# A two-layer graph network on one core: two operands of VectorE moved to a PSUM bank, one bank of window sums in place of two

## The chip, the cores and the metric

The kernel runs on one core of a Trainium2 chip. The metric is the device time of one execution in microseconds (us). Engines are named as in the profile: PE is TensorE, DVE is VectorE, ACT is ScalarE, POOL is GpSimd and SP is SyncE, which here only issues DMAs.

## The reference

A graph of 12,500 nodes with 64 features and 400,000 edges with 32 features, sorted by destination node, goes through two layers. Each layer normalises its input, applies a ReLU and adds its result to that input. The change touches the first layer alone.

```python
def _L0_gnn_ref(node_features, edge_index, edge_features, W1, b1, g1, be1, W2, b2, Wu, bu, gn, bn):
    src_idx, tgt_idx = (edge_index[0], edge_index[1])
    src_feats = node_features[src_idx]
    h = jnp.concatenate([src_feats, edge_features], axis=-1)
    h = jax.nn.silu(_layernorm(h @ W1 + b1, g1, be1))
    messages = jax.nn.silu(h @ W2 + b2)
    agg = jax.ops.segment_sum(messages, tgt_idx, num_segments=N)
    combined = jnp.concatenate([agg, node_features], axis=-1)
    updated = jax.nn.silu(combined @ Wu + bu)
    return _layernorm(updated, gn, bn)
...
h = jnp.maximum(_layernorm(x, axis=-1), 0.0)
x = x + _L0_gnn_ref(h, edge_index, edge_attr_32, ...)
h = jnp.maximum(_layernorm(x, axis=-1), 0.0)
x = x + _L1_gnn_ref(h, edge_index, ...)   # sum over edges, then two matrix products
```

## The kernel before

The product of the source features with their half of W1 is made once per node and stored in device memory, so that an edge only has to fetch a row of it. Then the first layer's edge stage runs over 391 blocks of 1024 edges; a block is 8 columns of 128 edges (`BC` = 8), and four blocks (`UN` = 4, four buffers of most kinds) make a round. For each block:

- GpSimd fetches the rows of the source nodes with eight indirect DMAs (L725, "gathers" below), one for each column. Ahead of a block's gathers it waits on `g_z`, until VectorE has used the rows of the block four back (`AHEAD` = 4), and once a round on `g_idx`, until the indices of the round are copied.
- SyncE loads the edge features (L786) as soon as the edge products of the block four back are done.
- TensorE multiplies the edge features with their half of W1 (edge products, L738); VectorE adds the gathered rows to that out of PSUM, which gives z (L1018, semaphore `g_z`).
- Once a round ScalarE squares the z of four blocks (L959) and VectorE sums the squares (L1000) and takes inverse roots of them in 12 small steps (`rstd_step`, L274 to L283) on a 128x32 tile in `st`. The normalised block is z times its inverse roots (L1041).
- TensorE transposes it (L745), ScalarE makes the hidden layer (L973), TensorE the second products (L751), ScalarE the messages by feature (L761), TensorE turns them back (L756) and ScalarE copies them to SBUF as messages (L765).
- VectorE makes one-hots (L777): each edge's number in a window of `WIN` = 40 nodes is compared with the numbers 0 to 39 in `winf`. TensorE multiplies messages with one-hots (window sums, L770) into one of two PSUM banks, `ag[0]` and `ag[1]`, by turns. VectorE adds the two halves of that bank to the node sums `cT` (L810 and L814; the second one signals `g_add`).

The whole stage is written out by Python without a loop on the chip. Every engine has its own order, given by a function `step` for the block numbers it works on: in step j TensorE makes the window sums of block j - 14, the edge products of block j + 1, the transposes of j - 8, the back transposes of j - 12 and the second products of j - 10, in that order. VectorE makes z of block j, the normalised block j - 6, the one-hots of j - 12 and the additions of j - 15, with the chain of inverse roots spread over two steps of each round. Engines meet only by semaphores: one counter for each kind of result, and `wait(engine, counter, number)` ahead of its use. PSUM has eight banks; the window sums held banks 6 and 7.

The kernel has a second path for graphs whose edges don't fit the windows, behind a flag. It isn't taken here.

## Time and profile before

| | |
|---|---|
| median of 3 runs | 6729.33 us (6721.15 to 6786.16) |
| the profiled execution | 6730.64 us, span 6728.9 us |
| instructions | 74,878 |
| busy share of the span | PE 54%, PEld 43%, DVE 37%, ACT 31%, POOL 62% |
| granted TensorE clock, mean | 0.728 |

The span is the stretch from the first to the last instruction that the profiler saw on the core; the execution's own time is 1.7 us more. PE is matmuls, PEld the loading of their weights, which overlaps with them. Busy shares are means over stages that differ: of the page's 40 slices of the span, the 2nd to the 28th are the edge stage of the first layer, and the last twelve are mostly the second layer. A row of a time line has the start in us, the duration in us, the engine, the line in the kernel, the operation, output and inputs, their shapes (partitions x elements) and, in brackets, how long the engine was idle before it and what ended that ("issue": nothing that the profile shows; "remote": a semaphore whose setter the profile doesn't show beside it). Consecutive rows of an engine may overlap, since the next instruction starts while the last writes of the one before it are still on their way.

### The profile page before, as it was taken

To read this page: it belongs to the slowest core of one execution; us is meant where nothing else is said; L and a number is where in the kernel's file an instruction comes from. 1 tells how busy PE (TensorE), PEld (TensorE's weight loads), DVE (VectorE), ACT (ScalarE), POOL (GpSimd) and SP (SyncE) were. 2 spreads that over 40 slices of the span, in tenths; PEclk is the share of its full clock that TensorE was granted. 3 is DMA by queue.
4 is the path that set the end of the run, shared out by engine and by line. 5 is a ranking of instruction groups with operands and counts; after the bars stand their busy time and mean duration, and the time that the engine had idled before them with its cause. 6 is when DMAs were issued, how large, how long until landed. Compare 5 with 4: busy or idle time off the path is not lost. (4 is left out here: it accounts for less than half of the span.)

```text
span 6728.9 us, 74878 instructions
## 1 busy us (share of the span) xinstructions
PE 3657.5 (54%) x23503; PEld 2891.1 (43%) x23503; DVE 2521.0 (37%) x5224; ACT 2066.1 (31%) x2933; POOL 4185.8 (62%) x4140
## 2 busy tenths in 40 slices
PE   6334444444444444444444444444657888888887
PEld 5223333323333323233223332333447777777775
DVE  6222222222222223222222222222475666666663
ACT  2012212212122212212122221221345565665654
POOL 3766666666666666666666666666356566565661
PEclk9566666666666666666666666666658999999999
DMA  3111111111111111111111111111120000000001
GB/s 88 43 31 34 34 35 34 34 33 34 34 34 35 34 34 35 34 34 34 34 34 34 34 34 34 35 33 35 26 45 18 17 18 18 17 18 17 18 18 42
DMA packets 266211, 216.80 MB, mean 32 GB/s; under 512 B 148754, under 2 KB 199186, under 8 KB 265490
## 3 DMA queue, kind: packets, MB, share of 16 engines
q0 software_dynamic: 130048, 133.43, 10.5%
q1 hardware_dynamic: 135954, 80.85, 4.3%
q8 instruction: 98, 1.61, 0.1%
q14 instruction: 111, 0.91, 0.0%
HBM read 199.59 MB, written 14.40 MB: 32 GB/s over the span
## 5 line engine op out<-in xcount | busy, mean ns | idle before, releaser
L725 POOL DMA_INDIRECT gat<-layer_rows,idx x3992 | 4003.0, 1003 | 2160.4 <-issue 1553.4
L1018 DVE TENSOR_TENSOR edge_buffers<-ps,gat 128x512 f32<-128x512 f32 x391 | 270.4, 692 | 3243.7 <-remote 2901.2
L756 PE MATMUL ps<-ident,node_buffers 128*128 128x128 f32 x1564 | 322.2, 344 | 1753.4 <-issue 1148.5
L1577 ACT ACTIVATE node_buffers<-ps 125x800 bf16<-125x800 f32 x1152 | 948.9, 838 | 645.8 <-PE ps L1628 519.7
L973 ACT ACTIVATE edge_buffers<-ps,gcol 128x512 f32<-128x512 f32 x391 | 304.9, 780 | 2601.3 <-remote 1826.2
L756 PEld LDWEIGHTS ps<-ident,node_buffers 128*128 128x128 f32 x1564 | 227.6, 176 | 1841.0 <-issue 1840.9
L1607 PE MATMUL ps<-edge_buffers,node_buffers 125*128 125x192 bf16 x7200 | 806.5, 255 | 1.2 <-issue 0.7
L1628 PE MATMUL ps<-node_buffers 128*128 128x200 bf16 x4608 | 643.4, 264 | 288.0 <-ACT node_buffers L1577 147.7
L751 PE MATMUL ps<-edge_buffers,w2d 128*128 128x512 f32 x782 | 575.5, 828 | 335.1 <-ACT node_buffers L761 297.8
L1607 PEld LDWEIGHTS ps<-edge_buffers,node_buffers 125*128 125x128 bf16 x7200 | 701.1, 142 | 15.1 <-issue 13.5
L770 PEld LDWEIGHTS ps<-one_hots,edge_buffers 128*128 128x128 f32 x3128 | 555.7, 251 | 300.2 <-issue 260.1
L738 PE MATMUL ps<-w1e,edge_buffers 128*128 128x256 f32 x1564 | 528.4, 457 | 191.5 <-issue 118.5
L1684 DVE TENSOR_TENSOR node_buffers<-iol,node_buffers 128x1024 bf16<-128x1024 bf16 x576 | 398.1, 691 | 583.6 <-PE ps L1628 482.5
L1628 PEld LDWEIGHTS ps<-node_buffers 128*128 128x128 bf16 x4608 | 413.2, 102 | 366.8 <-issue 244.0
L1686 DVE TENSOR_TENSOR node_buffers<-ioh,node_buffers 128x1600 bf16<-128x1600 bf16 x576 | 567.9, 986 | 0.0
L770 PE MATMUL ps<-one_hots,edge_buffers 128*128 128x80 f32 x3128 | 528.5, 328 | 6.2 <-DVE cT L814 3.9
L745 PE MATMUL ps<-ident,node_buffers 128*128 128x128 f32 x1564 | 317.2, 302 | 323.2 <-issue 321.4
L738 PEld LDWEIGHTS ps<-w1e,edge_buffers 128*128 128x128 f32 x1564 | 329.6, 234 | 199.8 <-issue 164.1
L745 PEld LDWEIGHTS ps<-ident,node_buffers 128*128 128x128 f32 x1564 | 218.0, 153 | 458.5 <-issue 427.6
L765 ACT ACTIVATE edge_buffers<-ps 128x512 f32<-128x512 f32 x391 | 231.8, 593 | 551.4 <-remote 487.4
L761 ACT ACTIVATE node_buffers<-ps,b2col 128x512 f32<-128x512 f32 x391 | 269.2, 688 | 421.9 <-remote 286.8
L751 PEld LDWEIGHTS ps<-edge_buffers,w2d 128*128 128x128 f32 x782 | 158.4, 252 | 371.8 <-issue 371.6
(186 smaller groups left out, 3002.7 us busy)
## 6 DMA issues: line engine op xcount, KB each, us to landing
gat<-layer_rows,idx POOLq DMA_INDIRECT x3992
edge_buffers<-in_edge_quads SPq DMA_DIRECT2D x391, 128.0 KB
node_buffers<-in_x SPq DMA_DIRECT2D x5, 625.0 KB
layer_rows<-node_buffers SPq DMA_DIRECT2D x25, 125.0 KB
residual_rows<-node_buffers SPq DMA_DIRECT2D x5, 625.0 KB
layer_rows<-node_buffers SPq DMA_DIRECT2D x5, 625.0 KB
node_buffers<-residual_rows SPq DMA_DIRECT2D x5, 625.0 KB
out<-node_buffers SPq DMA_DIRECT2D x25, 125.0 KB
```

Source lines behind the costliest of these rows:

```text
L725: pool.indirect_dma_start(out=gat[:, j, c, :], out_offset=None, in_=table[:, :], in_offset=bass.IndirectOffsetOnAxis(ap=idx[:, half, j, c: ...
L738: mm = pe.matmul(o[:, k * 4 * F:(k + 1) * 4 * F], ea[:, j, k, :], w1e[:, :], start=True, stop=True)
L745: mm = pe.transpose(o[:, k * 128:(k + 1) * 128], zn[:, j, 2 * k:2 * k + 2, :].rearrange("p c f -> p (c f)"), ident[:, :])
L751: return pe.matmul(mp[0][:, 0:PAIRS * 128], w2d[:, :], hT[:, j, :], start=True, stop=True)
L756: mm = pe.transpose(mp[1][:, k * 128:(k + 1) * 128], msgT[:, half, k * 128:(k + 1) * 128], ident[:, :])
L770: mm = pe.matmul(to[:, 0:2 * WIN], rows_of[:, 2 * k:2 * k + 2, :].rearrange("p c f -> p (c f)"), oh[:, j, 2 * k:2 * k + 2, :].rearrange("p ...
L973: a.activation(hT[:, s, :], tp[(j - HID) % 2][:, 0:PAIRS * 128], ACT.Silu, bias=gcol[:, 1:2], scale=gcol[:, 0:1]).then_inc(g_h, 1)
L1577: a.activation(cnt[0:TP, s, ch * 8 * T:(ch + 1) * 8 * T].rearrange("p (b k) -> p b k", b=2), built[ch % 2][0:TP, :, :], ACT.Copy).then_inc ...
L1607: mm = pe.matmul(wide, cnt[0:TP, s, t:t + (GW - 1) * T + 1:T], hparts[:, t, :, :].rearrange("p k f -> p (k f)"), start=(t == 0), stop=(t = ...
L1628: mm = pe.matmul(built[ch % 2][:, i // 2, (i % 2) * 2 * T:(i % 2 + 1) * 2 * T], ohl[:, ch // 2 % 2, k // 2, :, k % 2], ohk[:, ch // 2 % 2, ...
L1684: v.tensor_tensor(ohl[:, g % 2, :, :, :], iol[:, :, :].unsqueeze(1).broadcast_to([128, GP // 2, 128, 2]), spread(keyl, d, g, 128), ALU.is_ ...
L1686: v.tensor_tensor(ohk[:, g % 2, :, :, :], ioh[:, :, :].unsqueeze(1).broadcast_to([128, GP // 2, 2 * T, 2]), spread(keyh, d, g, 2 * T), ALU ...
```

## The change

Bank 7 of PSUM is no longer used for window sums. It holds two things in its place:

- `numbers`, a copy of the 40 numbers of `winf`, made once by VectorE at the start of the stage, with a new semaphore `g_num`. The one-hots read it from there, and each waits on `g_num` beside the wait that it had.
- `inverse`, 32 elements per partition, written by the last of the 12 steps of the inverse roots in place of `st`. The normalised blocks are multiplied by it from there.

So L777 and L1041, which had both inputs in SBUF, now have one of two in PSUM. All window sums go to `ag[0]` (bank 6). The window sums of a block therefore wait until the additions of the block just before it are done (`g_add` at n, where n - 1 stood). Nothing is changed on GpSimd, ScalarE and SyncE, and no instruction of TensorE is moved.

```diff
-        def rstd_step(v, k, total, y, t):
+        def rstd_step(v, k, total, y, t, result=None):
...
-            return v.scalar_tensor_tensor(y, t, 1.5, y, ALU.add, ALU.mult)
+            return v.scalar_tensor_tensor(y if result is None or k + 1 < RSTD else result, t, 1.5, y, ALU.add, ALU.mult)
...
-        def one_hot(v, j, rel):
+        numbers = ps[:, 7, 0:WIN]
+        inverse = ps[:, 7, 64:64 + UN * BC]
-            return v.tensor_tensor(oh[:, j, :, :], per_tile(winf[:, :], BC), bcast(rel, WIN), ALU.is_equal)
+        def one_hot(v, j, rel, of=None):
+            return v.tensor_tensor(oh[:, j, :, :], per_tile(winf[:, :] if of is None else of, BC), bcast(rel, WIN), ALU.is_equal)
...
+        g_num = sem("l0_numbers_ready")
...
-                        wait(pe, g_add, n + 1 - 2)
-                        window_sums(pe, s, msg[:, s, :, :], ag[(j - WSUM) % 2]).then_inc(g_sum, 1)
+                        wait(pe, g_add, n)
+                        window_sums(pe, s, msg[:, s, :, :], ag[0]).then_inc(g_sum, 1)
...
-                        rstd_step(v, k, st[:, 0, :], st[:, 1, :], st[:, 2, :]).then_inc(g_ra, 1)
+                        rstd_step(v, k, st[:, 0, :], st[:, 1, :], st[:, 2, :], inverse).then_inc(g_ra, 1)
...
-                        of = ag[(j - WADD) % 2]
                         to = window_of(v, n)
-                        add_even(v, to, of).then_inc(g_even, 1)
+                        add_even(v, to, ag[0]).then_inc(g_even, 1)
                         wait(v, g_even, n + 1)
-                        add_odd(v, to, of).then_inc(g_add, 1)
+                        add_odd(v, to, ag[0]).then_inc(g_add, 1)
...
-                                        bcast(st[:, 1, s * BC:(s + 1) * BC], F), ALU.mult).then_inc(g_n, 1)
+                                        bcast(inverse[:, s * BC:(s + 1) * BC], F), ALU.mult).then_inc(g_n, 1)
...
                         wait(v, g_sum, n + 1 - UN)
-                        one_hot(v, s, block_of(rel_all, n)).then_inc(g_oh, 1)
+                        wait(v, g_num, 1)
+                        one_hot(v, s, block_of(rel_all, n), numbers).then_inc(g_oh, 1)
...
                 with v.If(flagged(v) == 0):
+                    v.tensor_copy(numbers, winf[:, :]).then_inc(g_num, 1)
                     rounds(step, WADD)
```

The lines move by three or four in the changed kernel: z is L1022, the normalised block L1044, the one-hot L780, the reduction of the squares L1004, the additions L813 and L817.

On VectorE, one step near the start of the stage, before the change (`edge_buffers` is z, `node_buffers` the normalised block, `st` the squares' sums and inverse roots, `ps` PSUM, `gat` the gathered rows, `rel_all` the edges' numbers in their windows, `cT` the node sums; the names behind "waits" are semaphores):

```order
L1018 TENSOR_TENSOR edge_buffers<-ps,gat 128x512 [waits l0_z_normalised,rows_gathered0,l0_edge_products]
L1041 TENSOR_TENSOR node_buffers<-edge_buffers,st 128x512 [waits l0_z_transposed]
L777 TENSOR_TENSOR one_hots<-winf,rel_all 128x320 [waits l0_window_summed]
L805 TENSOR_LOAD base_int [waits l0_sums_added,l0_window_summed]
L805 ISA x2
L810 ISA
L810 TENSOR_TENSOR cT<-cT,ps 64x40
L814 TENSOR_TENSOR cT<-cT,ps 64x40 [waits l0_even_sums_added]
```

And the same step in the changed kernel:

```order
L1022 TENSOR_TENSOR edge_buffers<-ps,gat 128x512 [waits l0_z_normalised,rows_gathered0,l0_edge_products]
L1044 TENSOR_TENSOR node_buffers<-edge_buffers,ps 128x512 [waits l0_z_transposed]
L780 TENSOR_TENSOR one_hots<-ps,rel_all 128x320 [waits l0_numbers_ready,l0_window_summed]
L808 TENSOR_LOAD base_int [waits l0_sums_added,l0_window_summed]
L808 ISA x2
L813 ISA
L813 TENSOR_TENSOR cT<-cT,ps 64x40
L817 TENSOR_TENSOR cT<-cT,ps 64x40 [waits l0_even_sums_added]
```

The order is the same; the second operand of two instructions is in `ps`, and the one-hot has a wait more.

On TensorE, the second window sums of the stage and what is queued behind them, before the change (`w1e` is the edge features' half of W1, `w2d` is W2, `ident` the identity for transposes):

```order
L770 MATMUL ps<-one_hots,edge_buffers 128x80 [waits l0_one_hot_ready,l0_messages_ready]
L770 MATMUL ps<-one_hots,edge_buffers 128x80 x3
L738 MATMUL ps<-w1e,edge_buffers 128x256 [waits l0_z_ready,l0_edges_loaded0]
L738 MATMUL ps<-w1e,edge_buffers 128x256
L745 MATMUL ps<-ident,node_buffers 128x128 [waits l0_hidden_ready,l0_z_normalised]
L745 MATMUL ps<-ident,node_buffers 128x128 x3
L756 MATMUL ps<-ident,node_buffers 128x128 [waits l0_messages_ready,l0_messages_by_feature]
L756 MATMUL ps<-ident,node_buffers 128x128 x3
L751 MATMUL ps<-edge_buffers,w2d 128x512 [waits l0_messages_by_feature,l0_hidden_ready]
```

And in the changed kernel:

```order
L770 MATMUL ps<-one_hots,edge_buffers 128x80 [waits l0_sums_added,l0_one_hot_ready,l0_messages_ready]
L770 MATMUL ps<-one_hots,edge_buffers 128x80 x3
L738 MATMUL ps<-w1e,edge_buffers 128x256 [waits l0_z_ready,l0_edges_loaded0]
L738 MATMUL ps<-w1e,edge_buffers 128x256
L745 MATMUL ps<-ident,node_buffers 128x128 [waits l0_hidden_ready,l0_z_normalised]
L745 MATMUL ps<-ident,node_buffers 128x128 x3
L756 MATMUL ps<-ident,node_buffers 128x128 [waits l0_messages_ready,l0_messages_by_feature]
L756 MATMUL ps<-ident,node_buffers 128x128 x3
L751 MATMUL ps<-edge_buffers,w2d 128x512 [waits l0_messages_by_feature,l0_hidden_ready]
```

Here the second window sums already wait for additions, those of the first block; before, the third did, for the same ones.

## Rows read from the trace of the kernel before

**Rows 1.** The edge stage: stretch, us, busy (count) per engine, clock, DMA share, GB/s.

```profile
core 0: us, PE busy (x) PEld busy (x) DVE busy (x) ACT busy (x) POOL busy (x), PEclk, DMA share, GB/s
199.60:4757.10 4557.50, 1954.66 (x8323) 1403.27 (x8324) 1201.03 (x3140) 918.91 (x1323) 3019.60 (x3128) 0.65 0.16 34
```

**Rows 2.** GpSimd's gathers in that stage: busy us, mean ns, idle us before, releasers.

```profile
L725 POOL DMA_INDIRECT gat<-layer_rows,idx x3128 | 3019.6, 965 | 1544.4 <-issue 1346.1 <-DVE edge_buffers L1018 154.8 <-ACT idx L801 43.6
```

**Rows 3.** Time line of GpSimd around one of its stops in mid-stage.

```profile
2524.53 0.94 POOL L725 DMA_INDIRECT gat<-layer_rows,idx  x1 [0.30 <-issue]
2531.95 1.05 POOL L725 DMA_INDIRECT gat<-layer_rows,idx  x1 [6.48 <-issue]
2533.30 1.35 POOL L725 DMA_INDIRECT gat<-layer_rows,idx  x1 [0.30 <-issue]
...
2536.21 0.95 POOL L725 DMA_INDIRECT gat<-layer_rows,idx  x1 [0.30 <-issue]
```

**Rows 4.** Time lines of TensorE and VectorE around the same stop.

```profile
2496.40 1.07 PE L738 MATMUL ps<-w1e,edge_buffers 128*128 128x256 f32 x4
...
2530.49 0.69 DVE L1018 TENSOR_TENSOR edge_buffers<-ps,gat 128x512 f32<-128x512 f32 x1 [28.17 <-remote]
...
2531.70 0.48 DVE L777 TENSOR_TENSOR one_hots<-winf,rel_all 128x320 f32<-128x320 bf16 x1
...
2532.31 0.20 DVE L814 TENSOR_TENSOR cT<-cT,ps 64x40 f32 x1
2532.54 0.69 DVE L1018 TENSOR_TENSOR edge_buffers<-ps,gat 128x512 f32<-128x512 f32 x1
2533.15 0.68 DVE L1041 TENSOR_TENSOR node_buffers<-edge_buffers,st 128x512 f32<-128x512 f32 x1
...
2537.49 0.20 DVE L814 TENSOR_TENSOR cT<-cT,ps 64x40 f32 x1
...
2537.80 0.69 DVE L1018 TENSOR_TENSOR edge_buffers<-ps,gat 128x512 f32<-128x512 f32 x1
...
2547.64 0.69 DVE L1018 TENSOR_TENSOR edge_buffers<-ps,gat 128x512 f32<-128x512 f32 x1 [5.05 <-remote]
```

**Rows 5.** Time lines at the start of the stage: first block's last gather, first z.

```profile
208.62 0.94 POOL L725 DMA_INDIRECT gat<-layer_rows,idx  x1 [0.31 <-issue]
...
211.16 0.69 DVE L1018 TENSOR_TENSOR edge_buffers<-ps,gat 128x512 f32<-128x512 f32 x1 [13.83 <-DMA gat<-layer_rows,idx]
```

**Rows 6.** GpSimd in five rounds, from restart to restart: three of four blocks, one of three, one of five.

```profile
2905.40:2952.12 46.72, 30.73 (x32) 0.68 0.16 33
2952.12:2998.74 46.62, 30.72 (x33) 0.65 0.16 34
2998.74:3045.46 46.72, 31.06 (x32) 0.65 0.16 34
3513.49:3548.86 35.37, 23.02 (x24) 0.69 0.15 33
1960.48:2018.55 58.07, 38.80 (x41) 0.65 0.16 34
```

**Rows 7.** Three groups of VectorE in the stage.

```profile
L1018 DVE TENSOR_TENSOR edge_buffers<-ps,gat 128x512 f32<-128x512 f32 x391 | 270.4, 692 | 3243.7 <-remote 2901.2 <-PE ps L738 207.1 <-DMA gat<-layer_rows,idx 85.9
L1041 DVE TENSOR_TENSOR node_buffers<-edge_buffers,st 128x512 f32<-128x512 f32 x391 | 267.3, 684 | 3.5 <-issue 0.2
...
L777 DVE TENSOR_TENSOR one_hots<-winf,rel_all 128x320 f32<-128x320 bf16 x390 | 189.1, 485 | 0.0
```

**Rows 8.** Time line of TensorE behind the same restart.

```profile
2534.55 1.83 PE L770 MATMUL ps<-one_hots,edge_buffers 128*128 128x80 f32 x8
2536.17 1.53 PE L738 MATMUL ps<-w1e,edge_buffers 128*128 128x256 f32 x4
...
2540.12 1.07 PE L738 MATMUL ps<-w1e,edge_buffers 128*128 128x256 f32 x4
```

**Rows 9.** Time line of GpSimd: first gathers of the second and the fourth block after that restart.

```profile
2542.45 0.96 POOL L725 DMA_INDIRECT gat<-layer_rows,idx  x1 [0.30 <-issue]
...
2562.54 0.94 POOL L725 DMA_INDIRECT gat<-layer_rows,idx  x1 [0.30 <-issue]
```

## The prediction

> **What bounds the kernel now.** I read the views in this order: busy times of the whole first-layer stage, then GpSimd's gathers in it, then one restart of GpSimd in order of time, then whole rounds beside each other. The change touches only that stage, 4557.5 us from the first gather to the last [rows 1]. No engine fills it: GpSimd is busy 3019.6 us, TensorE 1954.7, VectorE 1201.0. GpSimd's idle 1544.4 us is of two kinds [rows 2]. Between gathers it is 0.30 us each, 3128 times, some 938 us. The other 606 us stand in lumps: after every fourth block or so GpSimd stops, for 6.48 us in the row shown, and goes on after VectorE has made z of a block four back (the wait on `g_z`) [rows 3, 4].
>
> So who makes z late? Not the gather: at the start of the stage z starts 1.6 us after the end of its block's last gather, and the row names the gather's DMA as its releaser [rows 5]. In the middle of the stage the edge products (L738) of the block in question start at 2496.40 and are recorded for 1.07 us, its own gathers ended long before, and yet z (L1018) starts at 2530.49 after 28.17 us of idle VectorE [rows 4]. The wait that ended last is on TensorE's sign that the edge products are done, and that sign comes some 33 us after the record. I don't know what holds TensorE's signs back; the rows say that they come late in a long stretch of each round and in a bunch at its end.
>
> The decisive view is whole rounds, cut from one restart of GpSimd to the next [rows 6]. Three rounds of four blocks have gathers of 30.73, 30.72 and 31.06 us and last 46.72, 46.62 and 46.72 us. Gathers that take 0.33 us more do not make the round longer; the stop at its end is that much shorter. A round of three blocks lasts 35.37 us, one of five 58.07. These lie on a line: 11.35 us for each block and 1.32 us for each restart. **The round has a pace of its own**, 11.67 us a block, that GpSimd's issue, 8 x (0.945 + 0.30) = 10 us a block, does not set.
>
> **The change, part by part.** The base of the sum is the profiled execution, 6730.64 us with a span of 6728.9; the median of the runs shown is 6729.33, 1.3 us less.
>
> 1. *One-hots and normalising read one operand from PSUM.* What it can free are gathers that VectorE holds up. Clean gathers take 0.94 to 0.95 us, the first two after a restart 1.05 and 1.35 [rows 3]. The 1.05 us one starts while L777 runs, the 1.35 us one while L1041 runs, and it ends its delay with it [rows 4]: both instructions read two operands from SBUF. In the whole stage the surplus is 3019.6 - 3128 x 0.945 = 63.6 us [rows 2]. That is the most that GpSimd can gain. On the path I take 0 of it, since rounds that already have less of this surplus are not shorter [rows 6]; the bounds are -63.6 and 0. The Trainium skill (SBUF — State Buffer, Who interferes with whom) says that a VectorE instruction with two SBUF inputs and a GpSimd instruction that reads SBUF exclude each other, the later one waiting for the whole of the earlier. The delayed gathers agree with it. By it alone the sum would be 6667 us, the first rival below.
>
> 2. *Their own duration.* Nearest rows [rows 7]: L1018 with a PSUM operand 692 ns, L1041 without 684, both 128x512. For L1041 that makes +8 ns x 391 = 3 us; L777 has 485 ns now, and I bound it by -50 and +100 ns, -20 to +39 us of VectorE time. All of it lies behind z in VectorE's queue, and in front of the next z VectorE idles (3243.7 us over the stage), so on the path 0. If that cover were gone the whole 42 us would count.
>
> 3. *The wait on `g_num`.* The copy of 40 numbers happens once, before the first gather has landed (13.83 us idle there [rows 5]): 0. Each one-hot has a second wait now; VectorE's queue behind it holds the sums' additions, then the next z. Its price isn't in the rows shown; bounds 0 and 0.1 us each, half of the 0.2 us that the smallest additions take [rows 4], 0 to 39 us of VectorE, under the same idle time: 0.
>
> 4. *The last step of the inverse roots writes PSUM.* It is one instruction a round, some 98 in all (391 / 4), with a tile smaller than that of the additions (0.2 us [rows 4]), in the same place in the queue. Bounds -0.1 and +0.1 us each, 10 us of VectorE either way; same cover: 0.
>
> 5. *One bank of sums.* This is the part with a risk. The window sums (L770) of a block wait now for the additions of the block just before, which stand in VectorE's queue behind z of the current block; before, behind z of the block before that. Behind that wait on TensorE stand the edge products of the next block, then transposes and second products; VectorE waits for those edge products, and GpSimd for VectorE. Worked out on the round shown: the first additions end at 2532.51. Window sums after that take 1.83 us, edge products 1.53 [rows 8], so the second z comes at about 2536 instead of 2532.54. It is followed by normalising, the reduction of the squares, a one-hot and additions, 4.95 us as now (2532.54 to 2537.49), then again 3.4 us on TensorE: the third z at about 2544.5 instead of 2537.80 [rows 4]. GpSimd needs the second z at 2542.45, the third 10 us later, the fourth at 2562.54 [rows 9]. The second has 6 us in hand, the third 7; the fourth, which comes at 2547.64 today, would come about 9 us later, 2556 to 2557, with 5 in hand. So on the path 0, **if TensorE's signs are as prompt there as they are now**. Bounds: 0 and the slower rival's price.
>
> Sum: 6730.64 + 0, against the median 6729.3 to 6731. I set 6735 and lean to the slow side by a few us, because in part 5 a few rounds will end one block early (each costs 46.69 x 3/4 - 35.37 = -0.35, so 0.35 us).
>
> **Rivals.** *GpSimd sets the pace after all (faster).* If a restart really follows GpSimd's stop and rounds of equal length are chance, every freed gather counts: 6730.64 - 63.6 = 6667. For it: GpSimd has the most busy time of the stage and the delayed gathers stand right where VectorE's instructions with two SBUF operands do [rows 3, 4]. Against it: [rows 6], where 0.33 us more in the gathers leave the round at 46.72.
>
> *The one bank shortens the rounds (slower).* Place: window sums behind the additions of the same step. If TensorE's signs come late earlier in the round, the third or fourth z misses GpSimd's need, and GpSimd stops after three or two blocks. From the line of [rows 6], rounds of three cost 11.79 us a block instead of 11.67, 0.12 x 391 = 46 us: 6777. Rounds of two cost 12.01, 0.34 x 391 = 132 us: 6863. It decides when the delay of the third z beyond the one worked out passes 7 us (rounds of two), or that of the fourth 5 us (rounds of three). For it: today the fourth z is already 6 us behind its own edge products (2540.12 and 1.07 us [rows 8], z at 2547.64 [rows 4]). Against it: fewer products crowd into the first 10 us after a restart. The Trainium skill (Perfetto Trace Analysis, Matmuls) advises that independent matmul groups rotate through PSUM banks, so that emptying one overlaps the next group; the change does the opposite, and by that rule this rival is what happens.
>
> *The change doesn't do what it says.* The gathers stay at 1.05 and 1.35 us because it is VectorE's writes or something else that holds them. The time is then the forecast's.
>
> **Chances.** Forecast 0.40; the change without its effect 0.10, same time; rounds of three 0.20 (6777); rounds of two 0.14 (6863); GpSimd's pace 0.16 (6667). Some 1% (67 us) is what a measurement of this kernel tells from no change. Faster by more needs more than the 63.6 us of the first rival: 0.11, since its surplus reads 48 to 79 us with the clean gather at 0.95 or 0.94. Slower by more: the rounds of two and a part of the mixed ones, 0.20. Within 1%: 0.69. The range has to hold 8 in 10: it starts just under the first rival at 6660 and ends at 6850, short of pure rounds of two.
>
> **What would show it.** Step 1: gathers' mean falls from 965 ns to about 945, and the first two after a restart are 0.94 to 0.95; right if the stop then grows from 6.4 to about 6.9 us with rounds of 46.7 us unchanged, wrong if rounds shrink to 46.1. Step 2: L1044 and L780 (the new lines) near 690 and 485 ns. Step 5: in a round the z's come some 5, 14 and 26 us after the first one; lumps of GpSimd's idle time still some 95 in number (606 / 6.4). More of them, of two or three blocks, is the slower rival; fewer, with a pace under 11.5 us a block, would mean that my line of [rows 6] is not what sets the time, and the prediction is wrong from its root.

## The result and the profile after

The changed kernel is slower: 6806.47 us median of 16 runs against 6736.77 of 16 of the kernel before, a ratio of 1.0097 with a 95% interval of 1.0069 to 1.0125, some 65 us (0.0097 x 6736.77). The ratio is taken over the fast runs; three slower ones of the changed kernel (6880.86 to 7180.81 us) are left out of it. The forecast was no change, 6735. The measured time lies inside its range of 6660 to 6850, next to the slower rival with rounds of three blocks (6777), which had a chance of 0.20.

The profiled execution of the changed kernel took 6839.86 us, with a span of 6837.9: 109 us more than the one of before. Only 57 of them lie in the edge stage, 4614.40 us in place of 4557.50 [rows 1]. Some 54 lie behind it, where the change does nothing (6837.9 - 4812.4 against 6728.9 - 4757.1). Nine of the experiments below ran the same unchanged part on chips where the kernel before took 6734 to 6740 us. In eight of their traces it lasts between 1943 and 2002 us and in the ninth (e9) 2061, beside 1972 before and 2026 here, and the profiled execution lies 33 us above the median of its runs, so most of the 54 us are scatter. The stage's 57 are put down to the change; they are close to the 65 of the ratio.

The edge stage of the changed kernel, with the columns of [rows 1]:

```profile
198.00:4812.40 4614.40, 2129.21 (x8316) 1564.51 (x8317) 1179.43 (x3140) 927.98 (x1325) 2951.32 (x3128) 0.66 0.16 34
```

GpSimd's gathers in it, with the columns of [rows 2]:

```profile
L725 POOL DMA_INDIRECT gat<-layer_rows,idx x3128 | 2951.3, 944 | 1669.2 <-issue 1009.7 <-DVE edge_buffers L1022 640.4 <-ACT idx L804 19.1
```

The gathers did become clean, 944 ns each in place of 965: 3019.6 - 2951.3 = 68 us less work on GpSimd. Its idle time grew by 1669.2 - 1544.4 = 125 us, and 125 - 68 = 57 is the whole loss of the stage.

VectorE's instructions that the change touches, in the same stage, answer to [rows 7]; the last row is the step of the inverse roots that now writes PSUM:

```profile
L1022 DVE TENSOR_TENSOR edge_buffers<-ps,gat 128x512 f32<-128x512 f32 x391 | 270.4, 692 | 3299.9 <-remote 2612.3 <-PE ps L738 331.7 <-issue 270.9
L1044 DVE TENSOR_TENSOR node_buffers<-edge_buffers,ps 128x512 f32<-128x512 f32 x391 | 265.6, 680 | 3.5
...
L780 DVE TENSOR_TENSOR one_hots<-ps,rel_all 128x320 f32<-128x320 f32 x391 | 189.0, 483 | 0.6 <-issue 0.4
...
L283 DVE SCALAR_TENSOR_TENSOR ps<-st 128x32 f32<-128x32 f32 x98 | 19.9, 203 | 3.3
```

None of them costs anything: 680 ns after 684, 483 after 485, and 203 beside the 194 of the steps that still write SBUF.

So the loss is in the stops. A round of the changed kernel on GpSimd, from the restart to the next one, answers to [rows 3]:

```profile
2501.24 0.94 POOL L725 DMA_INDIRECT gat<-layer_rows,idx  x1 [0.30 <-issue]
2506.89 0.94 POOL L725 DMA_INDIRECT gat<-layer_rows,idx  x1 [4.70 <-issue]
2508.14 0.94 POOL L725 DMA_INDIRECT gat<-layer_rows,idx  x1 [0.31 <-issue]
...
2535.60 0.94 POOL L725 DMA_INDIRECT gat<-layer_rows,idx  x1 [0.31 <-issue]
2542.30 0.96 POOL L725 DMA_INDIRECT gat<-layer_rows,idx  x1 [5.76 <-DVE edge_buffers L1022]
```

The first two gathers after a restart are clean now, but the stop comes after three blocks in place of four. VectorE in the same round, as in [rows 4]:

```profile
2505.43 0.69 DVE L1022 TENSOR_TENSOR edge_buffers<-ps,gat 128x512 f32<-128x512 f32 x1 [14.94 <-remote]
...
2507.24 0.20 DVE L817 TENSOR_TENSOR cT<-cT,ps 64x40 f32 x1
2511.38 0.69 DVE L1022 TENSOR_TENSOR edge_buffers<-ps,gat 128x512 f32<-128x512 f32 x1 [3.94 <-PE ps L738]
...
2525.23 0.69 DVE L1022 TENSOR_TENSOR edge_buffers<-ps,gat 128x512 f32<-128x512 f32 x1 [8.56 <-remote]
...
2540.82 0.69 DVE L1022 TENSOR_TENSOR edge_buffers<-ps,gat 128x512 f32<-128x512 f32 x1 [11.10 <-remote]
```

And TensorE, as in [rows 8]:

```profile
2507.59 1.97 PE L770 MATMUL ps<-one_hots,edge_buffers 128*128 128x80 f32 x8 [6.34 <-DVE cT L817]
2509.34 1.99 PE L738 MATMUL ps<-w1e,edge_buffers 128*128 128x256 f32 x4
...
2518.21 1.99 PE L738 MATMUL ps<-w1e,edge_buffers 128*128 128x256 f32 x4
...
2530.35 2.00 PE L738 MATMUL ps<-w1e,edge_buffers 128*128 128x256 f32 x4
```

The rows of this round hang together as follows. The first z of the round, at 2505.43, is the one that lets GpSimd go on. Behind it in VectorE's queue stand the additions (to 2507.44). TensorE, which stood still for 6.34 us until they were done, makes its window sums, and only then the edge products of the round's second block, from 2509.34. In the kernel before, the edge products of the second block were made ahead of the restart (GpSimd's at 2531.95 [rows 3]), on its TensorE:

```profile
2523.49 0.85 PE L738 MATMUL ps<-w1e,edge_buffers 128*128 128x256 f32 x3
2526.21 0.38 PE L738 MATMUL ps<-w1e,edge_buffers 128*128 128x256 f32 x1 [1.86 <-issue]
```

There two z's were ready at once when TensorE's signs came, at 2530.49 and 2532.54 [rows 4]; now one is. The fourth edge products of the changed kernel's round are done at 2532.35, but z follows at 2540.82, with the signs of the next stop; its gathers were issued by 2502.2 (the row at 2501.24).

TensorE's work on a block also takes longer here. Its window sums and edge products from 2528.59 on, after 6.47 us of idle time, ran at a granted clock of 0.50 (1.2 GHz), and these edge products took 2.00 us; in the kernel before the block at 2539 to 2543 followed on the one ahead of it, ran at 1.00 (2.4 GHz) and had edge products of 1.07 us [rows 8]. TensorE's busy time in the stage grew by 175 us (2129.21 - 1954.66). No run here tells what this adds to the loss.

The rounds of the changed kernel answer to [rows 6] (a count takes in a gather that an edge cuts):

```profile
2506.89:2542.30 35.41, 22.64 (x25) 0.64 0.16 34
2542.30:2577.69 35.39, 22.64 (x24) 0.64 0.16 35
2577.69:2599.55 21.86, 15.09 (x16) 0.66 0.17 35
```

The first two have 24 clean gathers each and last 35.4 us, just as the round of three blocks before did with gathers longer by 0.4 us in all (35.37).

### The profile page after: what moved, and what is told of

Read it like the earlier page. It is cut to its first block and busy times, and to the rows that moved or that the text cites. A ratio compares the mean times of both kernels' runs of the same rounds, so it can differ in the third digit from the quotient of the medians.

```text
span 6837.9 us, 75266 instructions
## 1 busy us (share of the span) xinstructions
PE 3848.0 (56%) x23503; PEld 3067.2 (45%) x23503; DVE 2499.1 (37%) x5225; ACT 2075.6 (30%) x2933; POOL 4097.8 (60%) x4140
## 3 DMA queue, kind: packets, MB, share of 16 engines
q0 software_dynamic: 130048, 133.43, 10.4%
## 5 line engine op out<-in xcount | busy, mean ns | idle before, releaser
L725 POOL DMA_INDIRECT gat<-layer_rows,idx x3992 | 3916.0, 981 | 2343.0 <-issue 1224.3
L770 PE MATMUL ps<-one_hots,edge_buffers 128*128 128x80 f32 x3128 | 623.2, 365 | 1594.0 <-issue 696.1
L1022 DVE TENSOR_TENSOR edge_buffers<-ps,gat 128x512 f32<-128x512 f32 x391 | 270.4, 692 | 3299.9 <-remote 2612.3
L770 PEld LDWEIGHTS ps<-one_hots,edge_buffers 128*128 128x128 f32 x3128 | 572.9, 272 | 1965.7 <-issue 1586.8
L1612 PEld LDWEIGHTS ps<-edge_buffers,node_buffers 125*128 125x128 bf16 x7200 | 707.0, 142 | 15.6 <-issue 14.1
L738 PE MATMUL ps<-w1e,edge_buffers 128*128 128x256 f32 x1564 | 646.2, 557 | 86.6 <-DVE edge_buffers L1022 50.7
L751 PE MATMUL ps<-edge_buffers,w2d 128*128 128x512 f32 x782 | 520.8, 755 | 203.0 <-ACT node_buffers L761 181.8
L756 PEld LDWEIGHTS ps<-ident,node_buffers 128*128 128x128 f32 x1564 | 248.4, 183 | 645.9 <-issue 645.7
L738 PEld LDWEIGHTS ps<-w1e,edge_buffers 128*128 128x128 f32 x1564 | 399.4, 281 | 149.0 <-issue 92.4
L745 PEld LDWEIGHTS ps<-ident,node_buffers 128*128 128x128 f32 x1564 | 280.7, 192 | 82.5 <-issue 46.4
L1044 DVE TENSOR_TENSOR node_buffers<-edge_buffers,ps 128x512 f32<-128x512 f32 x391 | 265.6, 680 | 3.5
```

Of the source, the lines that this page charges most:

```text
L725: pool.indirect_dma_start(out=gat[:, j, c, :], out_offset=None, in_=table[:, :], in_offset=bass.IndirectOffsetOnAxis(ap=idx[:, half, j, c: ...
L738: mm = pe.matmul(o[:, k * 4 * F:(k + 1) * 4 * F], ea[:, j, k, :], w1e[:, :], start=True, stop=True)
L745: mm = pe.transpose(o[:, k * 128:(k + 1) * 128], zn[:, j, 2 * k:2 * k + 2, :].rearrange("p c f -> p (c f)"), ident[:, :])
L751: return pe.matmul(mp[0][:, 0:PAIRS * 128], w2d[:, :], hT[:, j, :], start=True, stop=True)
L756: mm = pe.transpose(mp[1][:, k * 128:(k + 1) * 128], msgT[:, half, k * 128:(k + 1) * 128], ident[:, :])
L770: mm = pe.matmul(to[:, 0:2 * WIN], rows_of[:, 2 * k:2 * k + 2, :].rearrange("p c f -> p (c f)"), oh[:, j, 2 * k:2 * k + 2, :].rearrange("p ...
```

## The experiments

The theories at the start: **A**, the freed gathers are worth nothing, as GpSimd doesn't set the length of a round, and the one bank costs everything. **B**, the freed gathers brought their 64 us and the one bank took some 130. **C**, the operands in PSUM cost.

This table holds, for each kernel, the rounds of its trace by size (stretches between stops of GpSimd of over 0.5 us, number and mean length in us; 8 gathers are a block), the stage and the measured ratio to the kernel before. Kernels marked * ran on another chip, where the kernel before took 6855.99 us; their ratios are to that. Stretches cut inside a block and the first 17 blocks, which pass without such a stop, are left out.

| kernel | 8 gathers | 16 gathers | 24 gathers | 32 gathers | 40 gathers | stage us | one gather ns | ratio |
|---|---|---|---|---|---|---|---|---|
| before | 3 of 18.74 | - | 9 of 35.17 | 79 of 46.64 | 5 of 58.63 | 4557 | 965 | |
| after | 20 of 14.70 | 55 of 22.85 | 56 of 35.41 | - | - | 4614 | 944 | 1.0097 |
| e1, one bank alone | 3 of 19.17 | 1 of 20.96 | 106 of 35.32 | 1 of 46.82 | - | 4599 | 964 | 1.0086 |
| e9, the wait alone | 5 of 17.11 | 2 of 21.24 | 108 of 35.37 | 1 of 46.83 | - | 4604 | 962 | 1.0062 |
| e6, operands, two banks | 18 of 15.17 | 12 of 22.71 | 90 of 34.83 | 8 of 46.63 | - | 4589 | 946 | 1.0034 |
| e2, additions first | 1 of 27.34 | - | 124 of 36.39 | - | - | 4725 | 944 | 1.0237 |
| e4, products first | 25 of 16.52 | 21 of 22.41 | 91 of 35.25 | 2 of 48.16 | - | 4667 | 946 | 1.0145 |
| e5, products first, two banks | 12 of 16.33 | 3 of 22.96 | 40 of 34.84 | 28 of 47.29 | 20 of 59.48 | 4627 | 963 | 1.0080 |
| e7*, additions a step earlier | 2 of 21.71 | 2 of 24.01 | 120 of 36.73 | - | - | 4772 | 944 | 1.0265 |
| e8*, the same, two banks | 10 of 16.59 | - | 21 of 36.34 | 62 of 47.37 | 10 of 59.70 | 4670 | 963 | 1.0086 |
| p3*, half of the rows | 8 of 17.35 | 12 of 23.76 | 65 of 35.50 | 36 of 47.31 | - | 4639 | 929 | one run |

### One bank of sums, and nothing else

```diff
-                        wait(pe, g_add, n + 1 - 2)
-                        window_sums(pe, s, msg[:, s, :, :], ag[(j - WSUM) % 2]).then_inc(g_sum, 1)
+                        wait(pe, g_add, n)
+                        window_sums(pe, s, msg[:, s, :, :], ag[0]).then_inc(g_sum, 1)
...
-                        of = ag[(j - WADD) % 2]
+                        of = ag[0]
```

> The kernel before with one bank of window sums and nothing else of the change; one-hots and normalised blocks read SBUF alone. Theory A (the one bank is the whole cost, and freed gathers are worth nothing): ratio to before 1.010, as the whole change, with gathers back at a mean of 965 ns. Theory B (the freed gathers did bring their 64 us and the one bank took 130): ratio 1.019. Theory C (it is the operands in PSUM that cost): ratio 1.000 and rounds of four blocks as before.

Measured: 1.0086 (1.0053 to 1.0119). Gathers of this kernel, and two of its rounds:

```profile
L725 POOL DMA_INDIRECT gat<-layer_rows,idx x3128 | 3014.7, 964 | 1590.3 <-issue 1006.2 <-DVE edge_buffers L1018 551.9 <-ACT idx L801 32.2
```

```profile
2550.05:2585.51 35.46, 22.87 (x24) 0.64 0.15 34
2585.51:2620.86 35.35, 22.80 (x24) 0.64 0.14 33
```

The one bank by itself costs what the whole change costs, within the intervals. B would have 1.019 and C 1.000; both are out. Nearly all rounds have three blocks, at the 35.4 us of the clean ones.

### The wait, with two banks

```diff
-                        wait(pe, g_add, n + 1 - 2)
+                        wait(pe, g_add, n)
```

> The kernel before with one edit: the window sums wait for the additions of the block just before, as in the change, though they still go to two banks by turns. Theory A3 (the wait is the whole cost: the next window sums need TensorE's late sign of the last ones to have gone to VectorE and back, so the edge products of a round's second block start only after the restart, at 1 to 4 us, and the round ends with three blocks): as the one-bank kernel, ratio 1.006 to 1.011, most rounds of 24 gathers. Rival (writing and reading the same bank in turn costs by itself): ratio 1.000, rounds of 32 gathers.

Measured: 1.0062 (1.0030 to 1.0094), 108 rounds of three blocks. (The profiled execution, span 6865.6 us, took 2061 us behind the edge stage; its rounds are as long as those of the kernel above.) The restart at 2489.46 on its TensorE, window sums and then the second block's edge products, 2.7 us behind the restart:

```profile
2490.51 1.84 PE L770 MATMUL ps<-one_hots,edge_buffers 128*128 128x80 f32 x8
2492.14 1.99 PE L738 MATMUL ps<-w1e,edge_buffers 128*128 128x256 f32 x4
```

Two banks were written by turns here, and the rounds are those of one bank. So it is the wait that costs, not the bank. The ratio is 0.0024 under that of the one-bank kernel, which the intervals don't tell apart.

### Operands in PSUM, two banks of sums

The numbers and inverse roots stand in the second bank of the transposes, and the transposes have one bank. The edit is against the changed kernel; its lines that give the window sums two banks again are left out here:

```diff
-        numbers = ps[:, 7, 0:WIN]
-        inverse = ps[:, 7, 64:64 + UN * BC]
+        numbers = ps[:, 3, 0:WIN]
+        inverse = ps[:, 3, 64:64 + UN * BC]
...
-                        wait(pe, g_h, n + 1 - 2)
-                        transposes(pe, s, tp[(j - TURN) % 2]).then_inc(g_t, 1)
+                        wait(pe, g_h, n)
+                        transposes(pe, s, tp[0]).then_inc(g_t, 1)
```

> Numbers and inverse roots in PSUM as in the change, but in the second bank of the transposes, so that the window sums keep two banks and the transposes have one. Theory A (freed gathers are worth nothing): gathers at 944 ns, rounds of four blocks of 46.6 us with a longer stop, ratio 0.998 to 1.003. Theory B (freed gathers are worth their time): 0.990. If a single bank of transposes costs what a single bank of sums does: rounds of three, 1.007 to 1.012.

Measured: 1.0034 (0.9999 to 1.0069). One of its few rounds of four blocks, and one of three:

```profile
2494.57:2541.24 46.67, 30.25 (x33) 0.61 0.15 34
2541.24:2576.66 35.42, 22.73 (x25) 0.64 0.15 34
```

With clean gathers (946 ns) a round of four blocks is as long as before, 46.67 us. Where the rounds stay alike, the freed 0.6 us just lengthens the stop. But most rounds have three blocks here too. Whether the single bank of transposes does that or the operands isn't shown: the operands with both pairs of banks kept weren't tried, as the eight banks of PSUM were all taken.

### Ways around the wait

Three orders were to give the round its fourth block back, by theory A; none did so on the changed kernel, but for two rounds of e4. The additions ahead of z in VectorE's step, on the changed kernel:

```diff
+                    sums_added(e, j)
                     if s != 2:
                         z_ready(e, j)
...
                         hots(e, j)
-                        sums_added(e, j)
```

> The changed kernel with VectorE's additions of the window sums moved to the head of each step, ahead of z, so that the next window sums no longer wait behind z and the normalised block. Theory A: the one bank's cost is gone, rounds of four blocks of 46.7 us return although gathers stay at 944 ns; ratio 0.998 to 1.002. Theory B: the 64 us of the gathers come out, ratio 0.990. Theory C: nothing changes against the changed kernel, ratio 1.010.

Measured: 1.0237 (1.0183 to 1.0291), 124 rounds of three blocks of 36.39 us each, and none of four. None of the three theories had expected a time as long as that.

The edge products ahead of the window sums in TensorE's step, on the changed kernel and on the one before:

```diff
                 def step(e, j):
+                    edges(e, j + EARLY)
                     s, n = lagged(e, j, WSUM)
...
-                    edges(e, j + EARLY)
```

> The changed kernel with TensorE's edge products moved ahead of the window sums in each step. Theory A (the wait on the additions holds the next block's edge products back, so that only three z's in place of four fall into the first 20 us after a restart): z's at about -1.5, 1, 6 and 15 us around the restart again, rounds of four blocks, ratio to before 0.997 to 1.002. Rival (the additions themselves, in VectorE's queue, are late and hold z back): rounds of two and three stay, ratio 1.010.

> The kernel before with the same move of the edge products ahead of the window sums, and nothing of the change. Theory A: z's come a little earlier after a restart, some rounds become rounds of five (58.6 us for 5 blocks in place of 46.6 for 4); ratio 0.994 to 1.000. Rival (it is GpSimd's issue that counts, not the z's in a round): 1.000.

Measured: 1.0145 (1.0097 to 1.0193) on the changed kernel and 1.0080 (1.0049 to 1.0111) on the one before. The move costs by itself, with two banks too, where no loss was expected. Rounds of five did appear, 20 of them, as expected; 40 rounds of three came with them, which were not.

The additions one step earlier, again on both:

```diff
-        NORMED, TURN, HID, SECOND, FEAT, BACK, MSG, HOT, WSUM, WADD = 6, 8, 9, 10, 11, 12, 13, 12, 14, 15
+        NORMED, TURN, HID, SECOND, FEAT, BACK, MSG, HOT, WSUM, WADD = 6, 8, 9, 10, 11, 12, 13, 12, 14, 14
```

> The changed kernel with VectorE's additions one step earlier (lag 14 in place of 15). The window sums of a block then wait again for additions that stand behind z of the block before the current one, as with two banks, though they go to one bank. Theory A2 (what the one bank costs is that the edge products of a round's second block can no longer run ahead of the restart, because the window sums before them wait for additions behind z of its first block): the second z comes at about 0.6 us after a restart again, most rounds have four blocks, ratio 0.997 to 1.004. Rival (VectorE now waits itself for the window sums between two z's, and that costs as much): second z at 2 to 5 us, rounds of three, ratio 1.007 to 1.015.

> The kernel before with the same move of the additions and nothing of the change. Theory A2: the wait of the window sums was not late with two banks, so nothing is gained; rounds of four, ratio 0.997 to 1.003. Rival (VectorE's wait for the window sums costs by itself): rounds of three, 1.007 to 1.015.

Measured: 1.0265 (1.0220 to 1.0309) and 1.0086 (1.0056 to 1.0115). The theory in these expectations fell. Their rival gave too small a loss for the first kernel (1.007 to 1.015); for the second it gave the loss, though most rounds keep four blocks there. VectorE's z and its first additions in the trace of the changed kernel with that move:

```profile
L1022 DVE TENSOR_TENSOR edge_buffers<-ps,gat 128x512 f32<-128x512 f32 x389 | 268.4, 690 | 556.7 <-remote 290.8 <-PE ps L738 120.2 <-DMA gat<-layer_rows,idx 84.2
...
L813 DVE TENSOR_TENSOR cT<-cT,ps 64x40 f32 x374 | 70.4, 188 | 2972.6 <-remote 2680.1 <-issue 173.3 <-PE ps L770 119.1
```

VectorE's idle time, 3299.9 us ahead of z in the changed kernel, stands ahead of the additions here, 2972.6 us. Most of it ended with a sign from elsewhere, and what the additions wait for is TensorE's sign that the window sums are done; so that sign comes late too. With one bank the next window sums need that sign to have gone to VectorE and back, which would explain why an earlier place in VectorE's queue didn't help.

When edge products started, when they were done and when z was made, in us from GpSimd's restart (medians over the rounds of the trace that have the stated number of blocks, from one stop of over 2.5 us to the next). The second column counts the rounds whose second products started ahead of the restart:

| kernel, rounds | ahead in | 2nd: products, z | 3rd: products, z | 4th: products, z |
|---|---|---|---|---|
| before, 80 of four | 78 | -9.8 to -6.3, 0.6 | 4.2 to 5.4, 5.9 | 7.8 to 8.9, 15.1 |
| before, 8 of three | 0 | 0.9 to 2.9, 2.9 | 5.7 to 6.7, 9.2 | 9.3 to 10.3, 33.9 |
| after, 94 of three | 0 | 3.3 to 4.8, 4.9 | 8.8 to 9.8, 15.5 | 21.9 to 23.8, 33.9 |
| e1, 116 of three | 0 | 3.3 to 5.2, 5.2 | 9.5 to 10.7, 14.1 | 19.0 to 20.5, 33.9 |
| e9, 121 of three | 0 | 3.3 to 4.7, 4.7 | 9.4 to 10.7, 14.2 | 19.8 to 21.5, 33.9 |
| e2, 124 of three | 1 | 0.4 to 2.4, 2.8 | 5.4 to 6.5, 9.9 | 9.3 to 10.4, 35.0 |
| e4, 97 of three | 37 | 1.1 to 2.6, 3.0 | 5.7 to 6.7, 9.9 | 10.4 to 11.6, 33.9 |
| e7, 122 of three | 46 | 0.4 to 2.1, 2.9 | 4.9 to 5.9, 10.7 | 9.3 to 10.4, 35.2 |
| e8, 61 of four | 60 | -13.0 to -9.7, 0.6 | 3.2 to 4.7, 5.9 | 7.1 to 8.2, 14.4 |
| e8, 21 of three | 4 | 0.9 to 2.5, 2.5 | 5.0 to 6.1, 8.6 | 8.5 to 9.6, 35.2 |
| e5, 32 of four | 23 | -0.6 to 1.0, 2.1 | 3.5 to 4.6, 6.2 | 7.0 to 8.0, 20.6 |
| e5, 40 of three | 23 | -0.6 to 1.3, 2.1 | 4.7 to 5.7, 7.1 | 8.1 to 9.2, 33.8 |
| e6, 17 of four | 15 | -15.4 to -12.8, 0.6 | 3.8 to 4.8, 4.9 | 7.3 to 8.3, 28.2 |
| e6, 95 of three | 54 | -1.6 to -0.1, 3.1 | 4.8 to 6.1, 8.2 | 8.6 to 9.6, 33.8 |

In the kernels with the longer wait (after, e1, e9) no second products ran ahead of the restart, and nearly all rounds have three blocks or fewer; in the kernel before they ran ahead in 78 of the 80 rounds of four and in none of the 8 of three. So the lost fourth block goes with second products that come after the restart. That the one makes the other isn't shown. In e6 the second products ran ahead in 54 of the 95 rounds of three, and in p1, below, 19 of the 24 rounds that had them after the restart kept four blocks or more. Nor does the time at which the fourth products are done part the two kinds. Of those done between 9 and 10 us after the restart in the kernel before, 34 of 39 had their z within 12 us; of those done between 8 and 9 us in e6, none of 29. Why TensorE's signs stop some 10 us after a restart isn't settled by these runs, nor why most products of e4 come after the restart though they stand further ahead in TensorE's order.

### What sets the length of a round

Two of the window sums' four matmuls left out, on the kernel before, so that half of each block's messages are not summed:

```diff
-            for k in range(PAIRS):
+            for k in range(PAIRS // 2):
```

> The kernel before with the window sums of half of each block left out (two of four matmuls with their weights, some 1.4 us of TensorE's recorded work a block by 1084 us for 391 blocks). Theory A in its strict form (TensorE's own work sets the pace of 11.35 us a block): the pace falls by up to 1.4 us to GpSimd's 10 us a block, some 6200 to 6300 us. If the pace is not TensorE's: 6730 as before.

Measured once: 6702.83 us beside 6734.5, at the fast end of the runs of the kernel before (6703 to 6791 in that batch). The stage took 4555 us in place of 4557, and 64 of the rounds still last 46.35 us for 32 gathers. TensorE's own work isn't the limit of the kernel before: with half of the matmuls of the window sums left out the stage stays as it is.

Seven gathers a block in place of eight, so that an eighth of the edges gets no source features:

```diff
-                        gather(pool, ptab, j // UN, s, g_gat[s])
+                        for c in range(BC - 1):
+                            gather_column(pool, ptab, j // UN, s, c, g_gat[s])
...
-                        wait(v, g_gat[s], rows_before(e, j) * (16 * BC) + 16 * BC)
+                        wait(v, g_gat[s], rows_before(e, j) * (16 * (BC - 1)) + 16 * (BC - 1))
```

> The kernel before with seven gathers for each block in place of eight (one edge column in eight gets no source features). Theory A (the pace is not GpSimd's): the stage keeps 11.67 us a block and GpSimd's stops grow from 6.4 to about 11.4 us, 6730 us. Theory B (GpSimd sets it): 1.25 us less for each of 391 blocks, some 490 us, 6240. A time between the two: gathers share in what sets the pace without setting it alone.

Measured once: 6193.68 us, some 540 less. Two of its rounds of four blocks, 28 gathers each:

```profile
477.70:518.80 41.10, 27.05 (x29) 0.67 0.16 35
518.80:559.90 41.10, 26.93 (x28) 0.71 0.15 36
```

By the line of the prediction, 11.35 us a block is 1.42 us for each of eight gathers, and a round of 28 is 28 x 1.42 + 1.32 = 41.1 (the median of its 50 rounds of 28 is 41.09, the mean 40.56). So that line goes by gathers, and the part of theory A that said the pace was not GpSimd's at all was wrong: the number of its gathers sets it, though not their length.

Half of the rows in each gather, as many gathers (half of the edges get no source features):

```diff
-                        gather(pool, ptab, j // UN, s, g_gat[s])
+                        for c in range(BC):
+                            pool.indirect_dma_start(
+                                out=gat[0:64, s, c, :], out_offset=None, in_=ptab[:, :],
+                                in_offset=bass.IndirectOffsetOnAxis(ap=idx[0:64, j // UN, s, c:c + 1], axis=0)).then_inc(g_gat[s], 16)
```

> The kernel before with gathers of 64 rows in place of 128 (half of the edges get no source features), as many gathers as before. If the 1.41 us for each gather in a round's length are for the rows that it fetches: rounds of 32 gathers end early, GpSimd's issue becomes the limit at 10 us a block or less, 6050 to 6150 us or below. If they are for the gather as an instruction: 46.6 us a round and 6735 us as before.

Measured once: 6972.6 us where the kernel before took 6855.99. Two of its rounds, of four blocks and of three:

```profile
2735.29:2782.23 46.94, 29.61 (x32) 0.65 0.10 23
2545.26:2580.71 35.45, 22.08 (x25) 0.69 0.10 22
```

The memory traffic fell from 34 to 23 GB/s and the rounds stayed: 47.31 us in the mean for 32 gathers, beside 47.37 in kernel e8 on the same chip with whole gathers and 46.64 in the kernel before on another. So the 1.4 us are for a gather as an instruction, not for its rows. The run as a whole was slower, which was not expected, and its loss isn't explained: it has 65 rounds of three, but its stage, 4639 us, is shorter than that of e8 (4670), and what follows the stage took 2134 us where e8 took 2069.

A small write of GpSimd behind each gather, on the kernel before:

```diff
-                        gather(pool, ptab, j // UN, s, g_gat[s])
+                        for c in range(BC):
+                            gather_column(pool, ptab, j // UN, s, c, g_gat[s])
+                            wait(pool, g_idle, n * BC + c)
+                            pool.memset(idle[:, :], 0.0).then_inc(g_idle, 1)
```

> The kernel before with a small write of GpSimd (128x64) behind each gather, some 0.1 to 0.2 us each, 3128 of them. Theory A (a round of 32 gathers lasts 46.6 us whatever GpSimd's issue takes, as long as that stays under it): the stop shrinks from 6.3 us by as much as the issue grows, 3 to 6 us a round, and the time stays within 30 us of 6735. Theory B (a restart follows GpSimd's stop by a fixed time, so that every us of issue counts): 300 to 600 us more, 7040 to 7340.

Measured: 1.0012 (0.9973 to 1.0052), 8 us more, at most 35. The gathers and writes in its trace:

```profile
L726 POOL DMA_INDIRECT gat<-layer_rows,idx x3128 | 3035.7, 970 | 946.4 <-issue 594.3 <-DVE edge_buffers L1023 285.5 <-ACT idx L802 59.9
L909 POOL MEMSET idle<- 128x64 f32 x3128 | 522.7, 167 | 88.5 <-remote 70.9 <-issue 9.6 <-POOL idle L909 3.4
```

Most of the writes fell into the 0.30 us that stood between gathers anyway, so the 0.1 to 0.2 us a gather of the expectation didn't come about. The stage less GpSimd's stops of over 0.5 us between two gathers is 4004.9 us here (4580.8 - 575.9) and 3942.8 before (4557.4 - 614.6): 62 us more of issue. By B all of it would show; the interval ends at 35. It mirrors the change, which took 68 us off GpSimd and gained nothing.

No kernel tried here is faster than the one before.

## Why the prediction failed where it did

**What bounds the kernel: right, with a correction.** A round has a length of its own, which shorter gathers don't change. That stands, from both sides (operands in PSUM with rounds of 46.67 us, slower issue at no cost that the runs can tell). It goes by the number of gathers, 1.42 us each, where the prediction gave it to blocks.

**Step 1, the freed gathers: right.** 944 ns, the first two after a restart clean, no gain. The Trainium skill (SBUF — State Buffer, Who interferes with whom) has the exclusion between a VectorE instruction with two SBUF inputs and GpSimd's reads; the traces agree, as one input in PSUM took the surplus away. The rival that would have paid for it (6667) is out by the one-bank kernel and by the slower issue. "Rounds of 46.7 us unchanged" failed for another reason, the last step.

**Steps 2 to 4, durations and the extra wait: right.** -4 and -2 ns for the two instructions, +9 for the step that writes PSUM, and no idle time ahead of the one-hots (0.6 us in all).

**Step 5, one bank of sums: wrong, and the loss comes from it.** The sum put it at 0; by itself it cost 42 us of stage and a ratio of 1.0086 (e1), and the wait without the bank 1.0062 (e9). The prediction had the wait and its place right, and worked out z's 4.0, 12.5 and 24.5 us after the restart (2536, 2544.5 and 2556.5 less 2531.95). Measured in rounds of three: 4.9, 15.5 and 33.9. The fourth edge products came in time, done at 23.8, before the 30.6 at which GpSimd needs their z (2562.54 [rows 9] less 2531.95); what failed is the condition that carried the step, "if TensorE's signs are as prompt there as they are now". They are not: that sign came 10 us later, with the next stop. Why they are not stays open. A warning stood in the trace of before: the fourth z, 6 us behind its own products, was the last one that came ahead of the next stop, and I counted its room against GpSimd's need alone.

**The slower rival: this is what happened, in the main.** It named the place, the first condition that broke (the fourth z) and the price: 46 us for rounds of three, 6777. The one-bank kernel, with 106 rounds of three, lost 42 us of stage (4599.4 - 4557.4), the changed kernel 57. The rounds of two in the changed kernel don't cost more by themselves: 22.85 / 2 = 11.43 us a block, less than the 12.01 of the line. Its 20 rounds of one block do, 14.70 us each, 61 us above 11.67 a block, where the kernel before had 3 of them (21 us above). The Trainium skill (Perfetto Trace Analysis, Matmuls) wants groups to rotate through banks, and the time went that rule's way; the kernel with two banks and the longer wait (1.0062) shows that rotating without a shorter wait saves little or nothing here.

**Chances.** 0.20 for slower by over 1% and 0.69 for within 1%: the ratio, 1.0097, is on that border. That the time lies in the stated range is due to the rivals, which the range was drawn to hold, and not to the sum behind 6735. The likeliest case should have been rounds of three.

## What to carry to other kernels

Time freed on the busiest engine can't be counted on until a stretch with less of that work has been seen to be shorter; stretches of the trace that differ in it by chance answer that before any change is made. When a double buffer becomes a single one, follow the whole round trip of the new wait, signals included, and ask whether work that ran ahead of a stop can still do so: here one block's products no longer did, and most rounds lost a block with it, though no run shows how the one leads to the other. Room against a need isn't room against the last moment at which a signal still comes through.

## What the runs showed of the hardware that I had not expected

- While GpSimd issues gathers back to back, a round costs some 1.42 us for each gather, though one is issued every 1.245 us. Half of the rows in each leave that as it is (47.31 us for 32 beside 47.37), an eighth fewer gathers take it away in proportion (41.1 us for 28).
- TensorE's signs come within some 6 us, in the medians of the rounds, for second and third products that are done up to 10.7 us after a restart of GpSimd, and 22 to 26 us late for the fourth ones of rounds of three in e2, e4, e5, e6, e7 and e8, done between 9.2 and 11.6 us. They come 10 to 13 us late in the changed kernel, e1 and e9, where these are done at 20.5 to 23.8 us.
- The kernel before took 6855.99 us on one chip and 6734 to 6740 on the others: 1.7 to 1.8% more, where the change is worth 1%.
